# A fused attention and mixture-of-experts layer: three row-pair buffers, separate space for the late bf16 parts, and the early part placings issued from SyncE

## The edit

The rows' pair buffers `xs`, and those of the results `y_sb`, become three instead of two, so that the load of pair i+3 waits for the transposes of pair i. SyncE issues the W1 load of a slot ahead of the store of the pair. The bf16 parts of the late half get space of their own (in `probs_all`), so that chunk 2 no longer waits until the early half is placed; the first exp waits for the late placings instead. All 24 early placings are issued by SyncE, where 12 of them were issued by ScalarE; the order of the placings goes by part, then by key and query. Several buffers (`sums_of`, `o_sb`, `nmT`, `y_sb`) move into tiles that are dead by then, which makes the room. In the attention, VectorE's `finish_rows` comes in the third unit of a batch instead of the fourth.

```diff
--- before.py
+++ after.py
@@ -78,6 +78,8 @@
         low = sb("low", [P, TILES, LOW])
         latn = sb("latn", [P, TILES * L])
         latT = sb("latT", [P, CT])
+        sums_of = [latn, latT]
+        o_sb = [low[:, :, :].rearrange("p j l -> p (j l)")[:, i * TPB * D:(i + 1) * TPB * D] for i in range(2)]
         st = sb("st", [P, 12, TILES])
         bn = sb("bn", [P, TILES, 6])
         mean_var = sb("mean_var", [P, TILES, 2])
@@ -97,32 +99,33 @@
 
 
         rot = [[sb(f"rot{q}_{i}", [P, CT]) for i in range(2)] for q in range(2)]
-        part = [[sb(f"part{q}_{i}", [P, 2 * CT], BF16) for i in range(3)] for q in range(2)]
+        part_early = sb("part_early", [P, 6 * CT])
         stk = sb("stk", [P, 2, SLOTS, B * S], BF16)
 
-        xs = [sb(f"xs{i}", [P, 2, D]) for i in range(2)]
+        xs = [sb(f"xs{i}", [P, 2, D]) for i in range(3)]
         xsT = [sb(f"xsT{i}", [P, P]) for i in range(2)]
         hidT = [xnT[:, i * F:(i + 1) * F] for i in range(2)]
-        y_sb = [sb(f"y_sb{i}", [P, 2, D]) for i in range(2)]
+        y_sb = [xnT[:, 2 * F + i * 2 * D:2 * F + (i + 1) * 2 * D].rearrange("p (k d) -> p k d", k=2) for i in range(3)]
         acc = xn
 
         mx = sb("mx", [P, 2, TPB, 2, 2, 2])
         nm = sb("nm", [P, 2, TPB, 2, 8], BF16)
-        nmT = [sb(f"nmT{i}", [16, S], BF16) for i in range(4)]
+        nmT = [w_more[0:16, i * D:(i + 1) * D].bitcast(BF16) for i in range(3)] + [w_in[0:16, 0:D].bitcast(BF16)]
         probs_all = sb("probs_all", [P, 2 * STW])
         probs = [probs_all[:, i * STW:(i + 1) * STW] for i in range(2)]
         rt = probs_all[:, 0:STW].rearrange("p (k w) -> p k w", k=12)
         lat_g = probs_all[:, STW:STW + CT].rearrange("p (j l) -> p j l", l=L)
         lat_sq = probs_all[:, STW + CT:STW + 2 * CT].rearrange("p (j l) -> p j l", l=L)
         zeros = probs_all[:, STW + 2 * CT:STW + 3 * CT]
+
+        part = [[[home[:, (3 * q + n) * CT:(3 * q + n + 1) * CT].bitcast(BF16) for n in range(3)] for q in range(2)]
+                for home in (part_early, probs_all)]
         v_all = sb("v_all", [P, TILES, D])
         VP = TPB * G * VW
         v_all_pads = sb("v_all_pads", [P, GROUPS * VP])
         v_pad = [v_all_pads[:, g * VP:(g + 1) * VP] for g in range(GROUPS)]
-        sums_of = [sb(f"sums_of{i}", [P, 2 * S]) for i in range(2)]
         attn, recip = rot[0][0][:, :], rot[0][1][:, :]
         attn_last, recip_last = rot[1][0][:, :], rot[1][1][:, :]
-        o_sb = [sb(f"o_sb{i}", [P, TPB * D]) for i in range(2)]
         SEG = 2 * S // (P // 8)
         den = sb("den", [P, SEG])
         inv = sb("inv", [P, SEG])
@@ -200,15 +203,15 @@
         v_done = sem("v_done")
         s_vc = sem("s_vc")
         s_scat = sem("s_scat")
-        xs_loaded = [sem(f"xs_loaded{i}") for i in range(2)]
-        xs_first = [sem(f"xs_first{i}") for i in range(2)]
+        xs_loaded = [sem(f"xs_loaded{i}") for i in range(3)]
+        xs_first = [sem(f"xs_first{i}") for i in range(3)]
         xsT_done = sem("xsT_done")
         xsT_copied = sem("xsT_copied")
         pre_done = sem("pre_done")
         gelu_done = sem("gelu_done")
         y_done = sem("y_done")
         y_copied = sem("y_copied")
-        y_stored = [sem(f"y_stored{i}") for i in range(2)]
+        y_stored = [sem(f"y_stored{i}") for i in range(3)]
         s_gath = [sem(f"s_gath{i}") for i in range(4)]
         s_lexp = sem("s_lexp")
         s_gate = sem("s_gate")
@@ -275,7 +278,7 @@
                 if which == n + 1:
                     for c in range(2):
                         engine.dma_start(stk[64 * c + k:64 * c + ROWS:PARTS, q, :, half * 2 * CT:(half + 1) * 2 * CT],
-                                         part[q][n][64 * c:64 * (c + 1), :]).then_inc(placed[half][q], 16)
+                                         part[half][q][n][64 * c:64 * (c + 1), :]).then_inc(placed[half][q], 16)
 
         def slot_rows(ap, i, k):
             return ap[2 * i * P:(2 * i + k) * P, :].rearrange("(k p) d -> p k d", p=P)
@@ -299,27 +302,26 @@
                          W2.rearrange("e (c p) n -> p e c n", p=P)).then_inc(s_w2, 16)
             sp.dma_start(w_o[:, :, :], W_o).then_inc(s_wo, 16)
 
+            def load_w1(t):
+                e = nc.sync.value_load(expert[0:1, t:t + 1], min_val=0, max_val=E - 1)
+                sp.dma_start(w1[t % 4][:, :], W1b[bass.ds(e, 1)].rearrange("e d f -> (e d) f")).then_inc(w1_loaded[t % 4], 16)
 
             def load_slots(i):
 
                 k = min(2, SLOT_TILES - 2 * i)
-                sp.dma_start(xs[i % 2][:, 0:k, :], slot_rows(xs_dram, i, k)).then_inc(xs_loaded[i % 2], 16)
+                sp.dma_start(xs[i % 3][:, 0:k, :], slot_rows(xs_dram, i, k)).then_inc(xs_loaded[i % 3], 16)
 
             def store_y(i):
                 k = min(2, SLOT_TILES - 2 * i)
                 sp.wait_ge(y_copied, 2 * i + k)
-                sp.dma_start(slot_rows(ys_dram, i, k), y_sb[i % 2][:, 0:k, :]).then_inc(y_stored[i % 2], 16)
-
-
-            def load_w1(t):
-                e = nc.sync.value_load(expert[0:1, t:t + 1], min_val=0, max_val=E - 1)
-                sp.dma_start(w1[t % 4][:, :], W1b[bass.ds(e, 1)].rearrange("e d f -> (e d) f")).then_inc(w1_loaded[t % 4], 16)
+                sp.dma_start(slot_rows(ys_dram, i, k), y_sb[i % 3][:, 0:k, :]).then_inc(y_stored[i % 3], 16)
 
             sp.wait_ge(s_expert, 1)
             for t in range(4):
                 load_w1(t)
             for n, ready in enumerate((first_part, second_part, third_part)):
-                place_part(sp, 1, 0, n, ready)
+                for q in (1, 0):
+                    place_part(sp, q, 0, n, ready)
 
             def place_maxima(m):
                 sp.wait_ge(nmT_copied, m + 1)
@@ -330,14 +332,14 @@
 
             for t in range(SLOT_TILES):
                 i, odd = divmod(t, 2)
-                if odd and t + 3 < SLOT_TILES:
+                if odd and t + 5 < SLOT_TILES:
                     sp.wait_ge(xsT_done, t + 1)
-                    load_slots(i + 2)
-                if odd or t == SLOT_TILES - 1:
-                    store_y(i)
+                    load_slots(i + 3)
                 if t + 4 < SLOT_TILES:
                     sp.wait_ge(y_copied, t + 1)
                     load_w1(t + 4)
+                if odd or t == SLOT_TILES - 1:
+                    store_y(i)
                 if t == SLOT_TILES - 5:
                     place_maxima(0)
                 if t == SLOT_TILES - 1:
@@ -435,7 +437,7 @@
                                         in_=xn[:, j, :], in_offset=None).then_inc(s_scat, 16)
 
             pool.wait_ge(s_scat, 16 * TILES)
-            for i in range(2):
+            for i in range(3):
                 pool.dma_start(xs[i][:, :, :], slot_rows(xs_dram, i, 2)).then_inc(xs_first[i], 16)
 
             pool.memset(v_all_pads[:, :], 0.0).then_inc(s_pad, 1)
@@ -468,15 +470,15 @@
                 pool.wait_ge(s_scaled, TPB * (b + 1))
                 pool.tensor_tensor(acc[:, j, :], acc[:, j, :], x_sb[:, j, :], ALU.add).then_inc(s_acc, 1)
 
-            for q in (1, 0):
-                for n, ready in enumerate((first_part, second_part, third_part)):
+            for n, ready in enumerate((first_part, second_part, third_part)):
+                for q in (1, 0):
                     place_part(pool, q, 1, n, ready)
             pool.wait_ge(s_vc, 4)
             pool.wait_ge(s_pad, 1 + GROUPS)
             for u in range(3):
                 place_values(u)
-            pool.wait_ge(y_stored[0], 16 * 6)
-            pool.wait_ge(y_stored[1], 16 * 6)
+            for i in range(3):
+                pool.wait_ge(y_stored[i], 16 * 4)
             for s in range(UNITS):
                 mask_unit(s)
                 if s + 3 < UNITS:
@@ -513,14 +515,14 @@
             def first_parts(q, chunk):
                 act.wait_ge(rot_sum[q], chunk + 1)
                 if chunk == 2:
-                    act.wait_ge(placed[0][q], 16 * 2 * PARTS)
+                    act.wait_ge(s_zero, 16 * ((SLOT_TILES + 3) // 4))
                 to = chunk % 2 * CT
-                nc.scalar.activation(part[q][0][:, to:to + CT], rot[q][0][:, :], ACT.Copy).then_inc(first_part[q], 1)
+                nc.scalar.activation(part[chunk // 2][q][0][:, to:to + CT], rot[q][0][:, :], ACT.Copy).then_inc(first_part[q], 1)
 
             def second_parts(q, chunk):
                 act.wait_ge(rest[q], chunk + 1)
                 to = chunk % 2 * CT
-                nc.scalar.activation(part[q][1][:, to:to + CT], rot[q][1][:, :], ACT.Copy).then_inc(second_part[q], 1)
+                nc.scalar.activation(part[chunk // 2][q][1][:, to:to + CT], rot[q][1][:, :], ACT.Copy).then_inc(second_part[q], 1)
 
             root(0)
             fourth_rows(0)
@@ -547,9 +549,6 @@
                 second_parts(1, chunk)
                 first_parts(0, chunk)
                 second_parts(0, chunk)
-                if chunk == 1:
-                    for n, ready in enumerate((first_part, second_part, third_part)):
```

(26 more changed lines are left out.)

## The computation

```
xn = layernorm(x)                                 # x: 8 x 256 x 128, float32
# attention, 16 heads of 8
q = xn @ W_q;  lat = layernorm(xn @ W_dkv) * gamma + beta      # 32 latent columns
k = lat @ W_uk;  v = lat @ W_uv
q, k = rope(q), rope(k)
attn = softmax(causal(q @ k.T / sqrt(8))) @ v;  attention = attn @ W_o
# feed-forward, top 1 of 8 experts
logits = xn @ Wr + br;  e = argmax(logits);  gate = softmax(logits)[e]
h = gelu(xn @ W1[e] + b1[e])                      # 128 -> 512
y = (h @ W2[e] + b2[e]) * gate                    # 512 -> 128
out = x + attention + y
```

## The kernel as it stood

| what | value |
|---|---|
| time, median of 3 (lowest, highest) | 288.55 us (286.7, 289.0) |
| the profiled execution, its own time | 285.66 us |
| its span in the trace | 283.9 us |
| PE, DVE, ACT, POOL busy | 204.0, 134.7, 113.4, 107.0 us |
| chain that ended last, by engine | PE 33%, DMA 21%, DVE 14%, ACT 10%, POOL 6% |
| largest line of that chain | DMA xs<-xs_dram, 12% |
| ACTq L277 in that chain | 5% |
| mean granted TensorE clock | 0.9 of full speed |
| x row-pair load, y row-pair store, issue to landing | 3.0 us, 2.1 us (median) |

### Profiler output for the unedited kernel

One profiled execution on the slowest core, in us unless ns is written; L12 is line 12 of the kernel. 1 busy time (PEld: TensorE's weight loads), 2 busy tenths in 40 slices (PEclk: granted clock), 3 DMA queues, 4 the chain that ended last, 5 costly groups with the idle time before them and its releaser, 6 DMA issues.

```text
span 283.9 us, 4969 instructions
## 1 busy us (share of the span) xinstructions
PE 204.0 (72%) x1744; PEld 129.0 (45%) x1744; DVE 134.7 (47%) x312; ACT 113.4 (40%) x227; POOL 107.0 (38%) x191
## 2 busy tenths in 40 slices
PE   0696599930636808578679878899787898888763
PEld 0583343200636708576457655344343444444343
DVE  3918778700543000002231424787676777865144
ACT  2411252001535304323332424675546465475730
POOL 5003277440044900000000000677656585858860
PEclk9999999995598786959995968999999999999688
DMA  7991072654065990534442410001101111111111
GB/s 188 322 236 39 12 232 77 175 179 143 1 172 154 258 246 19 153 98 130 130 124 73 106 38 29 14 14 29 29 20 45 28 39 33 35 34 43 52 46 39
DMA packets 25424, 27.21 MB, mean 96 GB/s; under 512 B 5044, under 2 KB 17972, under 8 KB 25396
## 3 DMA queue, kind: packets, MB, share of 16 engines
q1 hardware_dynamic: 20440, 19.28, 24.1%
q0 software_dynamic: 3040, 5.51, 7.8%
q10 hardware_dynamic: 1920, 2.10, 2.2%
HBM read 15.11 MB, written 5.23 MB: 72 GB/s over the span
## 4 chain that ended last, share of the span: by engine, by line
PE 33%; DMA 21%; DVE 14%; ACT 10%; POOL 6%; SPq 5%; issue 5%; ACTq 5%; POOLq 0%; DVEq 0%
DMA xs<-xs_dram 12%; PE bank L1076 7%; PE wide L1066 7%; ACTq L277 5%; POOL probs_all L455 5%; DMA rot<-inv_dram 4%; ACT probs_all L612 4%; PE bank L1032 3%; DVE mx L769 3%; PE bank L940 3%; PE bank L882 3%; DMA stk<-part 2%; DMA inv_dram<-inv 2%; ACT xnT L563 2%; SPq L361 2%
## 5 line engine op out<-in xcount | busy, mean ns | idle before, releaser
L455 POOL TENSOR_SCALAR_AFFINE_SELECT probs_all<-probs_all 128x512 f32<-128x512 f32 x64 | 40.8, 661 | 107.0 <-ACT probs_all L612 106.3
L612 ACT ACTIVATE probs_all<-wide 128x1536 f32<-128x1536 f32 x32 | 46.4, 1451 | 40.1 <-PE wide L972 39.7
L769 DVE TENSOR_REDUCE mx<-bank 128x2 f32<-128x512 f32 x64 | 41.1, 684 | 13.3 <-PE bank L951 13.3
L789 DVE TENSOR_TENSOR y_sb<-bank,w 128x128 f32<-128x128 f32 x23 | 6.7, 291 | 78.6 <-PE bank L1076 78.6
L1058 PE MATMUL wide<-ident,xs 128*128 128x128 f32 x23 | 8.4, 365 | 40.5 <-DMA xs<-xs_dram 34.5
L563 ACT ACTIVATE xnT<-wide,w 128x128 f32<-128x128 f32 x92 | 26.3, 369 | 22.9 <-PE wide L1066 22.8
L1076 PE MATMUL bank<-w,xnT 128*128 x184 | 30.8, 320 | 3.4 <-ACT xnT L563 2.8
L1032 PE MATMUL bank<-probs_all,v_all_pads 128*32 128x128 f32 (+1 forms) x512 | 28.7, 344 | 5.9 <-POOL probs_all L455 5.5
L1066 PE MATMUL wide<-xsT,w 128*128 128x128 f32 x184 | 32.2, 333 | 0.0
L1076 PEld LDWEIGHTS bank<-w,xnT 128*128 128x128 f32 x184 | 27.3, 228 | 6.6 <-issue 6.6
L1066 PEld LDWEIGHTS wide<-xsT,w 128*128 128x128 f32 x184 | 30.1, 247 | 0.2 <-issue 0.2
(11 more groups left out here) (131 smaller groups left out, 288.6 us busy)
## 6 DMA issues: line engine op xcount, KB each, us to landing
w<-in_W1b SPq DMA_DIRECT2D x23, 322.0 KB, 2.9
stk<-part POOLq DMA_DIRECT2D x24, 128.0 KB, 5.7
stk<-part SPq DMA_DIRECT2D x12, 128.0 KB
stk<-part ACTq DMA_DIRECT2D x12, 128.0 KB
ys_dram<-y_sb SPq DMA_DIRECT2D x11, 128.0 KB, 2.1
xs_dram<-probs_all SPq DMA_DIRECT2D x5, 256.0 KB, 6.8
xs<-xs_dram SPq DMA_DIRECT2D x9, 128.0 KB, 3.0
out_rows<-o_sb SPq DMA_DIRECT2D x8, 128.0 KB, 1.9
```

The lines of the kernel that those rows point to most:

```text
L455: pool.affine_select(out=rows, in_=rows, compare_op=ALU.is_ge, fill=0.0, base=0, pattern=[[0, G], [1, P]], channel_multiplier=-1).then_inc ...
L612: nc.scalar.activation(probs[s % 2], p_st[:, :], ACT.Exp, scale=float(HD) ** -0.5).then_inc(exp_done, 1)
L769: v.tensor_reduce(mx[:, pp, 1, c, uu, :], bk.rearrange("p (a n) -> p a n", n=S), AX.X, ALU.max).then_inc(sm_read, 1)
```

## Expected

The prediction took the kernel, where the change acts, to be bound by waiting for row pairs, not arithmetic. Its terms, 6 + 21 + 7 - 2 = 32 us off 288.55, gave 256.5 us, range 247 to 268.

## Timing with the edit

Change in run time: -12.6%.

The changed kernel takes 251.66 us (250.58 to 254.19) against 288.77 us before: a ratio of 0.874, 95% interval 0.870 to 0.878. That is 37 us less; 32 were forecast, and the time lies inside the range of 247 to 268. The profiled execution took 248.83 us with a span of 247.0 us, 36.9 less than the span before. Some executions of any kernel are slower at a lower clock; ratios leave them out, so a ratio can differ a little from the quotient of two medians.

The account below looks back on a forecast made before the run.

Parts of the forecast that it names:

- the third row-pair buffer: Expert loop: row pairs asked for two slots ahead, about 5 us, covering the usual landing of 3.0 us.
- The first stretch: Loop from 72 to 107 us: DMA engines at full share need 23 us; 28 taken instead of 35, 7 us less.
- The rest: Loop from 107 to 176 us: fed steadily, it shrinks from 69 to between 44 and 54 us; 48 taken, 21 less.
- the 2 us given back for W1: Loop: 2 us added for SyncE's 24 placings delaying the fifth W1 load and for W1 loads becoming the next limit.
- The start of the loop: Ahead of the loop: ScalarE's 15.30 us of issuing and its wait for the early half go; start about 6 us earlier.
- the rows themselves land at 66.6 and that stays: Ahead of the loop: the rows' landing time was taken as unchanged, limiting the earlier start to about 6 us.
- W1 as the next limit: Loop: with row waits gone, W1 loads, 2.9 us to land, asked two slots ahead, limit it at about 2.3 us a slot.
- The attention: Stage from 176 us on: keeps its 108 us.

Follow-up runs that it names:

- the old front: Changed kernel with 12 of 24 early placings issued by ScalarE and chunk 2 waiting until the early half is placed: 263.2 us, ratio to before 0.906.

## Afterwards

### Why the prediction was right, and which of its terms were off

The forecast was 32 us less, 256.5 us; measured were 37 us less, 251.7 us against 288.8, a ratio of 0.874 (0.870 to 0.878).

**The main cause** is the third row-pair buffer, as forecast. Before, a row pair was asked for about one slot ahead of its use, and TensorE idled 34.5 us until pairs had landed: 7.0 us ahead of the loop and 27.4 inside it. After, it was 6.5 ahead and 0.6 inside. The forecast spoke of all 34.5 us, but the first 7.0 are for a load that no third buffer brings forward. With only that buffer taken away again the kernel took 273.3 us: some 21 of the 37 us. Its expert loop then took 100.4 us, against 78.7 in the changed kernel and 104.0 in the kernel before. A load that took 13 us to land, from 76.17 to 89.29 us, still cost only 0.55 us.

Why the lead was so short the forecast didn't say, and it is not only a matter of buffers. Before, the buffer for slots 8 and 9 was free at 88.2 us, and SyncE asked for the rows at 99.23, because in its program a W1 load stands ahead that waits for an earlier slot's result. The two pairs before it were asked for 6.2 and 11.3 us after their buffer was free. Two buffers with the row load moved ahead of that W1 load were not tried, so how much of the 21 us needs a third buffer, and how much only an earlier request, stays open.

**The size of the expert loop** was forecast closely. The first stretch, up to the result of slot 5, was to go from 35 to 28 us because the DMA engines would be nearly full: it went from 34.1 to 28.0, at a DMA share of 0.90. The rest was to give 21 us, with the clock rising once rows are always there: it gave 19.2 (70.0 to 50.8). About half of the gain from slot 11 on is clock: TensorE was busy 40.4 us at a granted clock of 0.85 and then 33.2 us at 1.00 for the same products. With the 2 us given back for W1 the loop was to shorten by 26 us, and did by 25.3. That it came so near is in part luck: 28 and 48 us were choices within 23 to 35 and 44 to 54, and in three other kernels with three row buffers and the late placings unchanged the loop took 76.7 to 79.4 us.

The Trainium skill, page "TensorE: Matmul & The Clock Gate", section "HAM oscillation — how this bites in real kernels", tells of the same thing, a matmul loop whose waits for DMA drop the clock to 1.2 GHz. The traces agree: 0.84 with two row buffers, 1.00 with three, from slot 11 on.

**The start of the loop was mis-sized**, 6 us forecast and 9.3 measured (7.7 to 9.3 over the five kernels that have the new front). The step that failed is "the rows themselves land at 66.6 and that stays". They landed at 63.1. The forecast counted only the 5.8 us by which ScalarE's copy came late, held by 15.3 us of issues and by the wait for the early half, and took the arrival of the rows as fixed. It isn't: with 12 of the 24 placings issued by ScalarE again, and nothing else put back, the rows were asked for at 60.6 instead of 57.9 us, when their scatter was complete, and landed at 68.6 instead of 63.1; the kernel took 258.1 us. All five kernels with one issuing queue had their rows at 63.1 to 64.7 us, all three with two at 66.6 to 68.6. The DMA engines moved the same from 46 to 66 us, 158 GB/s with one queue and 155 with two, so the second queue didn't move more; what it changed is which transfers waited. How the engines share between the queues no run isolates. With the wait for the early half put back as well the ratio to before was 0.906 instead of 0.874, 9.3 us with an uncertainty of about 3, which fits the later start. What that wait alone costs stays open: 0.906 with it and 0.891 without it have intervals that overlap.

The Trainium skill, page "DMA: Bandwidth & Descriptors", section "Issuing engines are not separate DMA queues", says that transfers from all engines run on the same 16 DMA engines and interleave, and that issuing from several saves only the issuing time, which it calls usually small relative to the DMA itself. The traces agree that little is saved: 24 placings were issued from 46.3 to 67.0 us on one queue and from 46.3 to 66.7 on two (46.1 to 65.2 in the kernel before). But the issuing held ScalarE for 15.3 and 16.7 us, a median of 1.3 and 1.4 us for each of 12 issues.

**W1 as the next limit** was named rightly, but too small, and its main reason was missed. The forecast had a steady pace of about 2.3 us a slot, from a landing of 2.9 us, without showing how the one gives the other. Such a pace exists: with the late placings held back until nine slots were done, slots 4 to 9 came 2.4 us apart, four of them with waits for W1 of 0.3 to 0.5 us. But in the changed kernel TensorE waited 8.5 us for W1, 7.7 of them for slots 4 to 7, because loads under the placings took up to 11.4 us to land. With the late placings held back, the waits up to slot 8 fell from 7.7 to 1.3 us. The whole kernel gained only 1.5% by it, as the traffic then met slots 11 to 13, which took 17.4 us instead of 9.4. The size of the loop came out right all the same, since its first stretch was sized by DMA bytes, and these waits lie inside it.

**The attention** was forecast unchanged, and took 104.4 instead of 106.7 us in the two traces. No effect of the change is shown by that: with finish_rows moved back the kernel took 251.8 us, the same, and the attention took 104.5 to 107.9 us in the six kernels that were tried from the changed one. Issuing the W1 load ahead of the store was worth nothing either: 252.2 us with the order turned back.

**What stays open.** The parts don't add up exactly: taken away from the full change, the third buffer is worth some 21 us and the front 9, together 30 of 37. Starting from the kernel before, the front with the rest but without the third buffer gave 16 us (ratio 0.944), and the third buffer with the rest but with the old front 27 us (0.906). An overlap of about 6 us would fit, the two changes each relieving the slots that are crowded by the placings, but each of the ratios is uncertain by about 1%, 3 us. The third result buffer and the moved tiles weren't tried alone; in the trace before VectorE never waited for a result store, so that buffer had no wait to remove there.

### What to carry to other kernels

Where an engine waits for a load at every step, first see how far ahead the load is asked for: the step's length against the landing time. Then see whether the request comes as soon as the buffer is free, or behind another wait in the issuing engine's program: for the first three pairs of the loop it came 6 to 11 us late here. One more buffer gives a whole step of lead (a pair, two slots, here), and it can pay more than the waits it removes when the waits also lower TensorE's clock: from slot 11 on it took 14.8 us off, of which 7.1 were idle time. Count transfers that nobody waits for as rivals of those that somebody does: which queue issues them, and when, moves the landing of the others. Traffic moved out of one crowded stretch must find a free one, or it is paid for there.

### What the runs showed of the hardware

- Issuing a DMA can hold an engine for long. The same placing took 0.60 to 1.59 us on SyncE's queue alone (median 0.62), 24 in 20.7 us, but 12 in 15.3 us on ScalarE's while SyncE issued too, 0.62 to 2.05 us each (median 1.28).
- Full DMA engines move 233 to 258 GB/s here while placings, W1 and rows are mixed (258 GB/s from 72 to 80 us and 240 from 80 to 92, the share at 1), and a 128 KB row load, whose median landing was 3.0 us in the kernel before, then takes up to 13.1.
- From 80 to 92 us TensorE was busy 7.3 of 12 us at a granted clock of 0.51, the lower level of 1.2 GHz nearly throughout, and from 105 us on, busy 33.2 of 37.4 us, at 1.00:

```profile
80.00:92.00 12.00, 7.30 (x32) 6.05 (x31) 0.58 (x2) 2.84 (x10) 3.37 (x9) 0.51 1.05 240
```
